# Attention softmax sums: two DMA-accumulated buffers and four ones products a head in place of eight, three query and key sets in place of four

## What was changed

Of the eight pair sums of a head, pair 0 and pair 1 are now written by GpSimd into two buffers of their own (`many`). Pairs 2 and 4 are added into the first and pairs 3 and 5 into the second by DMAs that GpSimd issues, one after the other for each buffer, 128 partitions x 4 KB each. TensorE takes four ones products a head: the first buffer and pair 6 in turn 0 of the next head, the second buffer and pair 7 in turn 1. Copying a head's values into `vs` moves from GpSimd to ScalarE. The query and key sets go from four to three, which makes room for the two buffers; with them a head's rows are loaded one head later than before.

```diff
--- before.py
+++ after.py
@@ -440,7 +440,7 @@
 def attend(nc, qa_d, ka_d, bq_d, kc_d, m_d, v_all, ao, rinv, ident_in):
     with ExitStack() as ctx:
         sb, psum, sem = allocators(nc, ctx, "at")
-        SLOTS = 4
+        SLOTS = 3
         STEPS = KT
         QB = P // DH
         QW = TQ // QB
@@ -448,14 +448,17 @@
         PAIRS = STEPS // 2
         PAHEAD = PB // 2
         PC = 4
+        JOINED = ((0, 2, 4), (1, 3, 5))
+        ORDER = (0, 6, 1, 7)
+        LOOSE = [m for m in range(PAIRS) if all(m != own[0] for own in JOINED)]
         KC = TK // CH
         NM = QT * KC
         MAX_END = 9
-        TURN_MAX = MAX_END + 1
+        TURN_MAX = MAX_END + 2
         FINISH = 4
-        MAKE_V = 1
+        MAKE_V = 6
         VALUES = {0: [(1, 7)], 2: [(0, 0), (0, 1)], 3: [(0, 2)], 4: [(0, 3)], 5: [(0, 4)], 6: [(0, 5)], 7: [(0, 6)]}
-        SUMS = {0: [(1, 5), (1, 6)], 1: [(1, 7)], 3: [(0, 0)], 4: [(0, 1)], 5: [(0, 2)], 6: [(0, 3)], 7: [(0, 4)]}
+        SUMS = {0: [(1, 0), (1, 6)], 1: [(1, 1), (1, 7)]}
         MB = 3
         ident = sb("ident", [P, P])
         ones = sb("ones", [P, DH])
@@ -464,6 +467,7 @@
         vs = [sb(f"vs{u}", [P, KT, DH]) for u in range(2)]
         pf = [sb(f"pf{u}", [P, TQ]) for u in range(PB)]
         pc = [sb(f"pc{u}", [P, TQ]) for u in range(PC)]
+        many = [sb(f"many{a}", [P, TQ]) for a in range(len(JOINED))]
         rt = [sb(f"rt{u}", [P, QT, DH]) for u in range(2)]
         mpart = [sb(f"mpart{u}", [P, QT, KC]) for u in range(2)]
         mrow = sb("mrow", [P, QT])
@@ -489,6 +493,7 @@
         av_done = sem("av_done")
         pair_made = sem("pair_made")
         sum_done = sem("sum_done")
+        added = [sem(f"added{a}") for a in range(len(JOINED))]
         out_taken = sem("out_taken")
         dve = sem("dve")
         LOADS = 7
@@ -519,6 +524,27 @@
 
                 self.n += 1
                 return self.base + self.n, (self.n - 1) % MB
+
+        def loose_index(j, m):
+
+            return j * len(LOOSE) + LOOSE.index(m)
+
+        def pair_tile(j, m):
+
+            for a, own in enumerate(JOINED):
+                if m == own[0]:
+                    return many[a]
+            return pc[loose_index(j, m) % PC]
+
+        def sum_count(j, m):
+
+            return j * len(ORDER) + ORDER.index(m) + 1
+
+        def added_count(j, m):
+
+            for a, own in enumerate(JOINED):
+                if m in own[1:]:
+                    return added[a], 16 * (j * (len(own) - 1) + own.index(m))
 
         EARLY = (NM, NM - 2 * MAX_END)
         BEFORE = sum(EARLY) // 2 + 1
@@ -560,27 +586,42 @@
         def _(pool):
             pool.memset(ones[:], 1.0).then_inc(ones_made, 1)
 
-            def make_v(i, u):
-                pool.tensor_copy(vs[u % 2][:],
-                                 v_all[:, bass.ds(i, 1), :, :].rearrange("p o k d -> p (o k) d")).then_inc(v_made, 1)
+            def room(j, m):
+
+
+                if m not in LOOSE:
+                    if j:
+                        pool.wait_ge(sum_done, sum_count(j - 1, m))
+                    return
+                if loose_index(j, m) < PC:
+                    return
+                i, k = divmod(loose_index(j, m) - PC, len(LOOSE))
+                if LOOSE[k] in ORDER:
+                    pool.wait_ge(sum_done, sum_count(i, LOOSE[k]))
+                else:
+                    pool.wait_ge(*added_count(i, LOOSE[k]))
 
             def add_pair(j, m):
 
                 pool.wait_ge(exp_done, j * STEPS + 2 * m + 4)
-                pool.wait_ge(sum_done, j * PAIRS + m + 1)
-                pool.tensor_tensor(pc[m % PC][:], pf[2 * m % PB][:], pf[(2 * m + 1) % PB][:],
+                room(j, m)
+                pool.tensor_tensor(pair_tile(j, m)[:], pf[2 * m % PB][:], pf[(2 * m + 1) % PB][:],
                                    ALU.add).then_inc(pair_made, 1)
+
+            def join(j, m):
+
+
+                into, count = added_count(j, m)
+                pool.wait_ge(pair_made, j * PAIRS + m + 1 + PAHEAD)
+                wait_count(pool, into, count - 16)
+                pool.dma_start(many[added.index(into)][:], pair_tile(j, m)[:], accum_op=ALU.add).then_inc(into, 16)
 
             def head(j):
                 for m in range(PAIRS):
                     add_pair(j, m)
-                    if m == MAKE_V and 0 < j < NHEAD - 1:
-
-                        pool.wait_ge(av_done, j * STEPS + PB)
-                        make_v(j + 1, j + 1)
-
-            make_v(0, 0)
-            make_v(1, 1)
+                    if m not in ORDER:
+                        join(j, m)
+
             for j in range(NHEAD):
                 head(j)
 
@@ -647,9 +688,12 @@
 
             def sums(j, m):
 
-                pe.wait_ge(pair_made, j * PAIRS + m + 1 + PAHEAD)
+                if m in LOOSE:
+                    pe.wait_ge(pair_made, j * PAIRS + m + 1 + PAHEAD)
+                else:
+                    pe.wait_ge(*added_count(j, [own[-1] for own in JOINED if m == own[0]][0]))
                 for s in range(QB):
-                    last = pe.matmul(into(1, s), ones[:], quarter(pc[m % PC], s),
+                    last = pe.matmul(into(1, s), ones[:], quarter(pair_tile(j, m), s),
                                      start=False, stop=(m == PAIRS - 1))
                 last.then_inc(sum_done, 1)
 
@@ -704,16 +748,26 @@
                 head(j, ring)
             values(NHEAD - 1, STEPS - 2)
             values(NHEAD - 1, STEPS - 1)
-            for m in range(PAIRS - 3, PAIRS):
-                sums(NHEAD - 1, m)
+            for t in range(PAIRS):
+                for back, m in SUMS.get(t, []):
+                    if back:
+                        sums(NHEAD - 1, m)
 
         @block.scalar
         def _(act):
             act.nop().then_inc(exp_done, 2)
 
+            def make_v(i):
+                act.activation(vs[i % 2][:].rearrange("p k d -> p (k d)"),
+                               v_all[:, i, :, :].rearrange("p k d -> p (k d)"), ACT.Copy).then_inc(v_made, 1)
+
             def head(j):
                 for n in range(STEPS):
                     N = j * STEPS + n
+                    if n == MAKE_V and 0 < j < NHEAD - 1:
+
+                        act.wait_ge(av_done, j * STEPS + PB)
+                        make_v(j + 1)
                     act.wait_ge(s_full, N + 1)
 
                     act.wait_ge(av_done, N + 1)
@@ -721,6 +775,8 @@
                         act.wait_ge(pair_made, j * PAIRS + n // 2 + 1)
                     act.activation(pf[n % PB][:], s_ps[n % 2][:], ACT.Exp).then_inc(exp_done, 1)
 
+            make_v(0)
+            make_v(1)
             for j in range(NHEAD):
                 head(j)
 
@@ -729,7 +785,6 @@
             vec.nop().then_inc(m_free, MB)
             vec.nop().then_inc(av_done, PB)
             vec.nop().then_inc(pair_made, PAHEAD)
-            vec.nop().then_inc(sum_done, PC)
             vec.nop().then_inc(out_taken, 1)
 
             def maximum(u, k, use, bank):
@@ -768,7 +823,7 @@
 
             def take_output(j, chain):
 
-                vec.wait_ge(sum_done, j * PAIRS + PAIRS + PC)
+                vec.wait_ge(sum_done, (j + 1) * len(ORDER))
                 vec.wait_ge(av_done, j * STEPS + STEPS + PB)
                 chain.mark(vec.transpose(ao[:, j, :, :].rearrange("p q d -> p (q d)"), o_ps[:, 0:QW]))
                 chain.mark(vec.transpose(rt[j % 2][:].rearrange("p q d -> p (q d)"), o_ps[:, QW:2 * QW]))
```

## The computation

```python
def _L0_xattn_ref(x_q, x_kv, w_q, w_kv, w_proj, w_rel):     # B=2, Tq=1024, Tk=2048, 16 heads of 32
    q, (k, v) = x_q @ w_q, split(x_kv @ w_kv)                # by heads
    logits = jnp.einsum('bhqd,bhkd->bhqk', q, k) * SCALE
    logits = logits + (i - j) * w_rel[0]                     # relative position bias
    attn = jax.nn.softmax(logits, axis=-1)
    out = jnp.einsum('bhqk,bhkd->bhqd', attn, v)
    return out.reshape(B, Tq, EMBED_DIM) @ w_proj
x = x + _L0_xattn_ref(_layernorm(x), ctx_1024, ...)
x = x + _L0_ffn_ref(_layernorm(x), ...)
```

## Where the time went without the edit

| | |
|---|---|
| time, median of 3 runs | 2735.23 us (2734.58 to 2736.22) |
| the profiled execution | 2738.4 us, its span 2736.6 us |
| TensorE matmul busy | 2522.2 us (92% of the span) |
| VectorE / ScalarE / GpSimd busy | 1873.7 / 968.7 / 1702.5 us |
| ones products (L652), whole kernel | 2048 matmuls, 152.3 us busy |
| pair sums on GpSimd (L571) | 256, 609.3 us busy, 2380 ns each |

### One profiled run, no edit

One profiled execution on the slowest core, in us unless ns is written; L12 is line 12 of the kernel. 1 busy time (PEld: TensorE's weight loads), 2 busy tenths in 40 slices (PEclk: granted clock), 3 DMA queues, 4 the chain that ended last, 5 costly groups with the idle time before them and its releaser, 6 DMA issues.

```text
span 2736.6 us, 37210 instructions
## 1 busy us (share of the span) xinstructions
PE 2522.2 (92%) x12650; PEld 1369.1 (50%) x12650; DVE 1873.7 (68%) x5684; ACT 968.7 (35%) x1878; POOL 1702.5 (62%) x1379
## 2 busy tenths in 40 slices
PE   7997999999999999989879998998989989988977
PEld 6885555555555555558544343333433433433333
DVE  4333777777777777725567777777777777777775
ACT  3221455555555555542022222222222222222222
POOL 1110566666666666666147777777777777777774
PEclk9997899999999999999899999999999999999999
DMA  6555021121211212042169999999999999999997
GB/s 208 175 161 136 19 54 37 44 47 37 54 37 37 54 37 51 6 177 102 45 250 386 419 419 419 410 412 414 403 418 411 414 413 405 415 412 412 398 419 289
DMA packets 195497, 647.02 MB, mean 236 GB/s; under 512 B 24600, under 2 KB 26136, under 8 KB 191704
## 3 DMA queue, kind: packets, MB, share of 16 engines
q0 software_dynamic: 147456, 536.94, 48.7%
q1 hardware_dynamic: 47856, 107.77, 13.5%
HBM read 610.48 MB, written 34.13 MB: 236 GB/s over the span
## 4 chain that ended last, share of the span: by engine, by line
PE 17%; POOL 14%; DVE 7%; DMA 7%; issue 6%; ACT 0%; POOLq 0%; DVEq 0%
POOL ring_all L1270 14%; PE ex_acc L1345 12%; DMA ring_all<-table,ex_idx 7%; DVE ring_all L1615 3%; PE ex_sim L1332 3%; PE ex_sim L1282 1%; DVE ex_pick L1574 1%; DVE ex_hot L1583 0%; DVE ex_hot L1580 0%; DVE ex_sel L1585 0%; PE ex_zp L1282 0%; PE ex_acc L1299 0%; PE ex_sim L1299 0%; PE ex_sim L1329 0%; ACT ex_diag L1432 0%
## 5 line engine op out<-in xcount | busy, mean ns | idle before, releaser
L1270 POOL DMA_INDIRECT ring_all<-table,ex_idx x1024 | 982.7, 960 | 400.3 <-issue 330.5
L1345 PE MATMUL ex_acc<-ring_all,ex_diag 128*128 128x512 f32 x2048 | 955.0, 624 | 137.9 <-ACT ex_diag L1432 137.9
L1615 DVE CUSTOM_DVE_ANT_0 ring_all<-ring_all,ex_xn 128x512 f32<-128x512 f32 x1024 | 642.0, 690 | 286.4 <-DMA ring_all<-table,ex_idx 285.8
L571 POOL TENSOR_TENSOR at_pc<-at_pf 128x1024 f32<-128x1024 f32 x256 | 609.3, 2380 | 324.0 <-ACT at_pf L722 323.9
L737 DVE TENSOR_REDUCE at_mpart<-at_m_ps 128x1 f32<-128x512 f32 x978 | 611.5, 683 | 221.8 <-PE at_m_ps L595 217.6
L1345 PEld LDWEIGHTS ex_acc<-ring_all,ex_diag 128*128 128x128 f32 x2048 | 407.3, 201 | 667.9 <-issue 618.0
L722 ACT ACTIVATE at_pf<-at_s_ps 128x1024 f32<-128x1024 f32 x512 | 496.4, 1021 | 449.7 <-PE at_s_ps L623 449.7
L1432 ACT ACTIVATE ex_diag<-ex_ident,ex_coef 128x128 f32<-128x128 f32 x1024 | 313.1, 388 | 298.5 <-DVE ex_coef L1636 288.0
L595 PE MATMUL at_m_ps<-at_ka,at_qa 100*128 100x512 f32 x978 | 378.5, 432 | 5.8 <-DVE at_mpart L742 1.5
L623 PE MATMUL at_s_ps<-at_qa,at_ka 102*128 102x512 f32 x1024 | 320.3, 399 | 0.3 <-ACT at_pf L722 0.2
L644 PE MATMUL at_o_ps<-at_pf,at_vs 128*32 128x256 f32 x4096 | 267.4, 384 | 0.0
(11 more groups left out here) (181 smaller groups left out, 1894.1 us busy)
## 6 DMA issues: line engine op xcount, KB each, us to landing
at_ka<-ka_d SPq DMA_DIRECT2D x96, 256.0 KB
ring_all<-table,ex_idx POOLq DMA_INDIRECT x1024, 6.4
at_qa<-qa_d SPq DMA_DIRECT2D x96, 128.0 KB
ao<-ctx_t SPq DMA_DIRECT2D x8, 1024.0 KB, 7.6
ka_d<-pj_hi SPq DMA_DIRECT2D x32, 256.0 KB, 3.0
ka_d<-pj_lo SPq DMA_DIRECT2D x32, 256.0 KB, 3.6
ao<-x SPq DMA_DIRECT2D x4, 1024.0 KB, 6.9
qa_d<-pj_hi SPq DMA_DIRECT2D x16, 256.0 KB, 2.0
```

Of the source, the lines that this page charges most:

```text
L571: pool.tensor_tensor(pc[m % PC][:], pf[2 * m % PB][:], pf[(2 * m + 1) % PB][:], ALU.add).then_inc(pair_made, 1)
L1270: pool.indirect_dma_start(ring[g % RG][:, k, :], None, table, bass.IndirectOffsetOnAxis(ap=idx[t % 2][:, n:n + 1], axis=0),).then_inc(rows ...
L1345: last = pe.matmul(acc[u][:], diag[g % 2][k][:], ring[g % RG][:, k, D:EW], start=(g == 0 and k == 0), stop=(g == PH - 1 and k == TOPK - 1))
L1615: chain.mark(vec.tensor_tensor_reduce(down, down, xn[t % NB][:], 1.0, 0.0, ALU.mult, ALU.add, hid[g % 2][:, k:k + 1]))
```

## On the chip

Change in run time: -1.7%.

| | before | after |
|---|---|---|
| time, median (range) | 2735.72 us (2734.58 to 2736.75) | 2687.98 us (2685.05 to 2690.29) |
| ratio, 95% interval | | 0.9825 [0.9808, 0.9842] |
| the profiled execution, its span | 2738.4, 2736.6 us | 2690.29, 2688.1 us |

A forecast was written before the change was run, and what follows sets the result against it. The prediction took TensorE to bound attention: 2735 us, less 56 us for four fewer ones products a head, plus 4 us for waits, gives 2683 us, with 8 chances in 10 between 2670 and 2722 us.

The forecast's parts named there:

- TensorE sets the pace: In attention, 600 to 900 us: TensorE's matmuls are busy 298.46 of 300 us, so work taken from it shortens the time.
- VectorE still fits: In a head of attention: VectorE, with about 21.3 us of work, fits a head shortened to about 27.0 us.
- The worth of the products: In attention: four fewer ones products a head, 0.44 us each, over 32 heads save 56 us.
- GpSimd keeps up: In a head: GpSimd's work with four DMA issues at 1.35 us each is 24.4 us, under the head's 27.
- A DMA add lands in time: In a head: an add takes the 16 DMA engines twice a gather's 1.3 us; slack before the ones products should hold.
- The 4 us for waits: At the head's end: some 4 us given back, as the last add meets SyncE's loads and turn 1 needs it.
- the collision that the prediction named: At a head's end: the last add meets SyncE's key and query loads and is wanted in the next head's turn 1.
- The other side: In turn 1: adds take 10 us or more, TensorE stands 3 us a head, 2775 us in all; slower given 0.11.

## Looking back

### Why the prediction was right, and which of its terms were off

The prediction was 2683 us, 52 us less than before; the measured time is 2687.98 us, 47.7 us less. The main cause is as forecast: TensorE sets the pace of attention, and four ones products a head fewer shorten a head, from 28.69 to 26.63 us in heads 1 to 27 of 0 to 31 (the steady heads below). A head is worked through in eight turns, 0 to 7; a ones product is the product by ones with which TensorE sums a tile over its partitions. The two terms of the forecast missed in opposite directions: the saving was put some 9 us too small and the waits some 10 us too small. That the total came within 5 us is in that part luck.

**TensorE sets the pace: right.** From 600 to 900 us its matmuls were busy 298.46 of 300 us before and 300.00 after. A steady head fell by 2.05 us. With everything of the change but the sums (three sets, the maxima turned one step later, the value copy on ScalarE), a head fell only to 28.57 us and the whole by 4.7 us; so 1.94 of the 2.05 us come from the products. That VectorE still fits was right too: it was busy 239.68 of 300 us.

**The worth of the products: too small.** The prediction took 0.44 us for a product and four products a head, 56 us in all. The 0.44 us is right: turn 7 fell from 3.51 to 3.06 us. But the four are five removed and one added. Turns 3 to 7 each lost one, 5 x 0.44 = 2.2 us; turn 1 gained one, and turns 1 and 2 together grew by only 0.29 us (6.96 to 7.25 us). The longer turn 1 seems to give VectorE time for its maxima: before, the taking of the output in turn 2 started 0.30 us into the turn, after it 0.14 us, and turn 2 became 0.14 us shorter; no run tried this apart. That makes 1.9 us a head. The other 0.1 us the prediction left out: the maxima are turned one step later, and turn 5 falls from 3.74 to 3.62 us with the rest of the change alone. At 2.05 us a head, 32 heads would have brought 66 us and not 56.

**GpSimd keeps up: right for a steady head, wrong at the end.** It was put at 24.4 us a head, with 1.35 us for an issue; the issue took 0.87 us behind 0.30 us of idle time and overlapped the next pair sum, and GpSimd was busy 255 of 300 us, 22.6 us of a head's 26.63. The heads at the end are shorter, because TensorE has no more maxima to make there: 23.11 and 19.58 us before. The prediction took the saving for all 32 heads alike and did not look at them. There GpSimd, at some 3.6 us for a pair sum with its add, and the adds it issues last, set the end: with the adds left out, the last two heads took 40.3 us in place of 47.5.

**A DMA add lands in time: right in the steady heads, not in head 28 and the last one.** The prediction took 2.6 us of all DMA engines for one; by the DMA share with the adds (0.65) and without them (0.19) it was some 3.1 us, an estimate. From issue to landing the median was 4.6 us, and about 8 us are there. Without the adds a steady head takes the same 26.63 us, so its four adds of 512 KB cost nothing there.

**The 4 us for waits: too small, and most of them in another place.** If heads 28 to 31 had also gained 2.05 us each, attention would have ended 13.8 us earlier than it did (8.2 us of gain missed, 5.6 us lost). Two of the causes were taken out singly:
- 4.9 us: in head 28 the last add was issued 0.15 us behind the key loads, where it is 1.04 to 1.21 us ahead of them in a steady head. It landed after 9.0 us, TensorE stood 1.99 us, and its clock then fell to half for six microseconds. With the loads held back until the add had landed, heads 28 and 29 took 26.63 us and the whole 2683.47 us. This is the collision that the prediction named, but it came once and not in every head.
- 5.0 us: in the last head TensorE stood 4.37 us for an add and made its last ones products at half the clock. With that head alone done with eight products and no adds, it took 19.0 us and not 24.0; the share of the wait and of the clock in this was not tried apart.

The rest is about 4 us. Without any adds the last two heads take 21.97 and 18.28 us in place of 23.49 and 24.01, and the last four 12.2 us less together; so the adds with their issues have 2.3 us of the rest. The other 1.7 us stay without any add: there these two heads gain only 1.1 and 1.3 us over the kernel before, and not 2.05. How the 2.3 us divide between GpSimd's issues and the adds was not tried.

**The other side.** Its mechanism, adds that land after turn 1 has begun, is real. With the last add of each head issued 1.8 us later, 0.59 us behind the loads, adds landed after up to 9.5 us, TensorE stood 2.0 us a head on average (600 to 900 us), and the kernel took 2775.05 us, 1.35% more than before. In the change as made the add is only 1.04 to 1.21 us ahead of the loads.

Of two rules of the Trainium skill the traces bear this much. Its page "DMA: Bandwidth & Descriptors", section "SWDGE vs HWDGE vs iDMA", says that each DMA engine has 16 internal queues, fed separately by GpSimd's software path and by the hardware path, and takes turns between them; the trace agrees in so far as an add that met SyncE's loads landed after 9.0 us and not 4.6, with the engines 0.92 to 1.04 busy from 1060 to 1066 us. In what portions they take turns no run here shows. Its page "TensorE: Matmul & The Clock Gate", part 1, gives 1.2 and 2.4 GHz as the two states of the clock gate; the granted clock of 0.50 after the wait and 1.00 in the steady heads agree.

### What to carry to other kernels

Where a matmul engine has no idle time, taking a few small products from it and giving the addition to DMAs is worth their full time, as long as the added transfers have slack: here 1.94 us of a 28.69 us head for four products, and nothing paid in the steady heads for four adds of 512 KB. Count such a saving by stretch of the schedule and not times the number of iterations: the last iterations here were bound by GpSimd and by the adds, and gave back 5.6 of 55.4 us. Order a transfer that is waited for ahead of bulk loads by a wait, not by luck: one line that held the loads back removed a loss of 4.9 us, and issuing the add 1.8 us later, behind the loads, cost 87 us.

### What the runs showed of the hardware that was not expected

- After a wait of TensorE of 1.99 us its granted clock was 0.50 for six microseconds. The head with the wait took 2.06 us more, the next one, which had no such wait, 2.85 us more. After such a wait (2.03 us) in the kernel whose last head alone was done without adds, the clock was 0.74 from 1066 to 1070 us and 0.89 for six microseconds, and the two heads took 3.4 us more together. In the run with the add issued later, waits of 0.8 to 3.6 us came in every head from 1 to 27, and the mean clock from 600 to 900 us was 0.95. What decides it is open.
- The issue of an add takes GpSimd 0.87 us, and the pair sum behind it starts about 0.26 us before the issue ends; its row then reads 2.67 us and not 2.39. The sum ends where 2.39 us counted from the end of the issue would put it (at 738.62 and 738.60 us in one head), so the longer row reads as overlap and not as a slower sum.
- The second add of head 28 (counted from 0 to 31) was issued 1.36 us later than usual, with no wait in the rows, and it was so at the same place in all four kernels that add by DMA in this head (1.66 us of idle time in each, in place of 0.30). A smaller delay, 1.05 us of idle time, stood before the first add of head 15. The cause stays open.
